# Paired output copies, k's swapped parity by DMA, and a bank for each group of turned probabilities in a two-layer transformer kernel

## The edit

Outputs of two units are written to the two halves of bank O, and one copy of 128 x 512 replaces two of 128 x 256. The four `kO` transposes, their copies and the four smaller GpSimd additions that fed them are gone; instead two DMAs of 256 KB for each token tile copy the transposed k between the partition halves (`swap_halves`). `q_tok` and `k_tok` hold one token tile instead of two, `prob` has 8 buffers instead of 6, `probT` 6 instead of 4. Each group of turned probabilities has a bank and a copying engine of its own in a table. The order of nearly all work on the four engines is written anew, the first output projection takes 4 pairs early instead of 6, and the loads of the second expert matrix are split around `swap_halves(1)` and `move_v(1)`.

```diff
-NP_, NPT = 6, 4
+NP_, NPT = 8, 6
-EARLY_PAIRS = 6
+EARLY_PAIRS = 4
+EARLY_WE2 = 3
+TURNED = {
+    0: ("O", "D"), 2: ("T1", "A"), 4: ("M", "A"), 6: ("T1", "A"), 8: ("T1", "A"), 9: ("T0", "A"), 10: ("T0", "A"),
...
+}
...
-        k_tok = sb("k_tok", [P, NT, NJ, 3, DK])
+        q_tok, k_tok = [sb(n, [P, H, DK]) for n in ("q_tok", "k_tok")]
...
-        def output_of(u):
+        def output_of(n):
...
+            if n < N0 // 2:
+                t, j = n // 2, n % 2 * 4
+                return oT[:, j:j + 4, t * P:(t + 1) * P], ps_o[:, :].rearrange("p (a q) -> p a q", a=4)
...
+            def swap_halves(t):
+
+                sp.wait_ge(emptied["kT", t], 1)
+                sp.wait_ge(emptied["kT", t + 2], 1)
+                for s in range(2):
+                    half, other = slice(s * DK, (s + 1) * DK), slice((1 - s) * DK, (2 - s) * DK)
+                    sp.dma_start(k1[half, t, 1, :, :, :], k1[other, t, 0, :, :, :]).then_inc(k_swapped[t], 16)
...
+            swap_halves(0)
             move_v(0)
 
             sp.wait_ge(s_ready, 2 * N0)
             sp.wait_ge(pv_done, N0)
             sp.dma_start(we1[:, :, :], t_in["We1"].rearrange("e d f -> d e f")).then_inc(we1_loaded, 16)
-            for e in range(E):
-                sp.dma_start(we2[:, e, :, :], t_in["We2"][e].rearrange("(f p) d -> p f d", p=P)).then_inc(we2_loaded, 16)
+            load_we2(range(EARLY_WE2))
+            swap_halves(1)
             move_v(1)
+            load_we2(range(EARLY_WE2, E))
...
                         after("kT", tile_of(u) + 2 * f)
-                        after("kO", tile_of(u) + 2 * f)
+                    pe.wait_ge(k_swapped[tile_of(u)], 32)
...
+            def turn_probs(k):
+
+                o, blocks = banks[TURNED[k][0]], 2 * keys_of(k // 2) // P
+                for n in (k, k + 1) if blocks == 2 else (k,):
+                    pe.wait_ge(norm_ready, n + 1)
...
             def outputs(u):
...
+                o = ps_o[:, u % 2 * T:(u % 2 + 1) * T]
+                after_copy(2 * u)
+                if keys_of(u) > P:
+                    after_copy(2 * u + 1)
+                if u >= 2 and u % 2 == 0:
+                    after_outputs(u // 2 - 1)
...
 (TensorE's order, from kT of tile 1 on)
+            turn("kT", 3)
+            after_copy(17)
+            outputs(8)
+            outputs(9)
+            after_copy(19)
+            turn_probs(22)
+            after("q", 3)
+            turn("qT", 1)
+            after_copy(20)
+            turn_probs(23)
+            after("v", 1)
+            turn("qT", 3)
+            after_copy(21)
+            place()
+            outputs(10)
+            after("kT", 1)
+            after("qT", 1)
+            scores(12)
...
+            out_projection1(0)
...
+            outputs(12)
...
+            def copy_output(n):
+                dve.wait_ge(pv_done, 2 * n + 2)
+                dve.tensor_copy(*output_of(n)).then_inc(o_copied, 1)
...
 (GpSimd, rotate)
+                if t:
+
+                    pool.wait_ge(emptied[name + "T", m - 1], 1)
+                dst = (q_tok if name == "q" else k_tok)[:, NJ * f:NJ * f + NJ, :].rearrange("p (j b) d -> p j b d", b=2)
                 pool.tensor_tensor(dst, c, s, ALU.add).then_inc(rotated, 1)
-                if name == "k":
-                    pool.tensor_tensor(k_tok[:, t, 4 * f:4 * f + 4, 0, :], c[:, :, 1, :], s[:, :, 1, :], ALU.add).then_inc(rotated, 1)
```

More of the change, by code:

```diff
@@ L77, in engines_of @@
     return TASKS[name, m][1]
-def rotations(name, m):
-    return sum(1 + (n == "k") for n, _ in ROTATED[:ROTATED.index((name, m))]) + 1
 def tile_of(u):
@@ L180, in build @@
         we1_loaded, we2_loaded, out_stored = sem("we1_loaded"), sem("we2_loaded"), sem("out_stored")
-        v_left, v_moved = [[sem(f"{n}{t}") for t in range(NT)] for n in ("v_left", "v_moved")]
+        v_left, v_moved, k_swapped = [[sem(f"{n}{t}") for t in range(NT)] for n in ("v_left", "v_moved", "k_swapped")]
         v_dram = nc.dram_tensor("v_scratch", (T, HD), F32, kind="Internal").ap()
@@ L195, in build @@
         norm_ready = sem("norm_ready")
-        t_copied = [sem("t_copied_even"), sem("t_copied_odd")]
+        t_copied = {k: sem(f"t_copied{k}") for k in TURNED}
         pv_done, o_copied = sem("pv_done"), sem("o_copied")
@@ L479, in scores @@
                             t, n = h // HPT, h % HPT
-                            last = pe.matmul(o[:, a * T:(a + 1) * T], q1[rows, t, n, :, :].rearrange("p j t -> p (j t)"),
-                                             k1[rows, t, n, :, :, :].rearrange("p e j t -> p (e j t)"), start=True, stop=True)
+                            last = pe.matmul(o[:, a * T:(a + 1) * T].rearrange("p (e c) -> p e c", e=2),
+                                             q1[rows, t, n, :, :].rearrange("p j t -> p (j t)"),
+                                             k1[rows, t, :, n, :, :].rearrange("p e j t -> p e (j t)"), start=True, stop=True)
                         if a == 1:
                             last.then_inc(s_ready, 1)
[L485 to L495, removed]
-            def outputs(u):
-                after_copies(u)
-                if u:
-                    after_outputs(u - 1)
+            def turn_probs(k):
+                o, blocks = banks[TURNED[k][0]], 2 * keys_of(k // 2) // P
+                for n in (k, k + 1) if blocks == 2 else (k,):
+                    pe.wait_ge(norm_ready, n + 1)
+                    for b in range(blocks):
+                        at = (n - k) * T + b * P
+                        last = pe.transpose(o[:, at:at + P], prob[:, n % NP_, b * P:(b + 1) * P], ident[:, :])
+                last.then_inc(t_ready, 1)
+            def outputs(u):
+                o = ps_o[:, u % 2 * T:(u % 2 + 1) * T]
[4 more added lines that the diff above has]
+                    after_outputs(u // 2 - 1)
                 if u < N0:
@@ L537, in _ @@
             transpose_x(0)
+            project_qk0("Q", 0)
             project_qk0("K", 0)
-            project_qk0("Q", 0)
+            after("xT", 0)
+            project_qk0("K", 1)
             project_qk0("Q", 1)
+            after("K", 0)
+            scores(0)
+            after("Q", 1)
             after("Q", 0)
-            scores(0)
-            project_qk0("K", 1)
-            after("K", 0)
+            scores(1)
+            project("V", 0)
+            after("K", 1)
+            project_qk0("K", 2)
             project_qk0("Q", 2)
[L546 to L549, removed]
+            after_exps(0)
+            project_qk0("Q", 3)
+            after("V", 0)
             project_qk0("K", 3)
+            after("K", 2)
+            project("V", 1)
+            after("Q", 3)
             scores(2)
+            scores(3)
+            after("V", 1)
+            project("V", 3)
             after("Q", 2)
[L553 to L558, removed]
             project("V", 2)
             after("K", 3)
+            turn_probs(0)
             threshold()
-            scores(3)
             scores(4)
-            after("V", 0)
+            after("V", 2)
+            turn_probs(2)
+            scores(5)
+            after_copy(0)
             outputs(0)
-            turn_probs(1)
-            after("threshold", 0)
[L568 to L573, removed]
+            outputs(1)
+            after("V", 3)
+            turn_probs(4)
+            after_copy(2)
+            turn_probs(6)
+            scores(6)
+            after_copy(6)
+            turn_probs(8)
+            after("threshold", 0)
+            turn_probs(9)
             outputs(2)
[L575 to L578, removed]
             outputs(3)
@@ L599, in _ @@
-            after("xT", 1)
-            turn_probs(7)
-            after("k", 0)
-            project("v", 2)
-            after("k", 2)
[L604 to L612, removed]
-            after("v", 0)
-            turn("kT", 2)
-            after("q", 2)
-            turn("qT", 0)
-            after_copies(7)
@@ L618, in _ @@
-            turn("kO", 2)
-            after("kT", 2)
-            transpose_x(2)
-            after("out", 1)
-            turn("qT", 2)
-            after("xT", 2)
-            project("k", 1)
-            after("kO", 2)
-            project("k", 3)
-            after("v", 2)
-            project("v", 1)
-            after("kO", 0)
-            after("qT", 2)
-            scores(8)
-            after("qT", 0)
-            after("v", 1)
-            scores(9)
-            after("kT", 0)
-            logits()
@@ L637, in _ @@
-            after("k", 3)
-            turn("kO", 1)
-            turn("kT", 1)
-            after_exps(16)
-            project("q", 1)
-            after("k", 1)
-            project("q", 3)
-            after_exps(18)
-            project("v", 3)
-            after("logit", 0)
-            turn("kT", 3)
-            after("q", 1)
-            scores(10)
-            after("v", 3)
-            scores(11)
-            after("kT", 3)
-            turn("qT", 1)
-            after("kT", 1)
```

(360 more changed lines are left out.)

174 lines of the change are left out of this document (66 added, 108 removed), and 26 rows, old and new, of tables (TASKS, TURNED).

## The program it belongs to

```python
xn = _layernorm(x)
x = x + attn0(xn) + xn @ ternary(w).T * alpha + bias   # attn0: causal, softmax(q k^T * sqrt(64))
xn = _layernorm(x)
x = x + attn1(xn) + moe(xn)
...
# attn1: the projection is cut into heads by a plain reshape
q = q.reshape(B, N_HEADS, N, HEAD_DIM)     # from (B, N, N_HEADS * HEAD_DIM)
q, k = apply_rope(q), apply_rope(k)
w = softmax(q @ k^T / sqrt(HEAD_DIM)); out = (w @ v).reshape(B, N, N_HEADS * HEAD_DIM) @ wo.T
# moe: top-1 router over 8 experts, 32 slots each, gelu between the expert's two matrices
```

## The kernel as it stood

| | before |
|---|---|
| median of 3 runs (lowest to highest) | 103.16 us (100.12 to 104.43) |
| profiled execution: its time | 99.29 us |
| span of its slowest core on the page | 97.2 us |
| spans of the 8 cores | 95.2 to 97.4 us |
| granted TensorE clock | 1.00 on all cores |
| PE busy | 90.0 us (93%) |
| VectorE / ScalarE / GpSimd busy | 65.7 / 62.3 / 56.0 us |
| DMA | 11.96 MB |

### Its profile

One profiled execution on the slowest core, in us unless ns is written; L12 is line 12 of the kernel. 1 busy time (PEld: TensorE's weight loads), 2 busy tenths in 40 slices (PEclk: granted clock), 3 DMA queues, 4 the chain that ended last, 5 costly groups with the idle time before them and its releaser, 6 DMA issues.

```text
span 97.2 us, 2394 instructions; the slowest of 8 cores (95.2 to 97.4 us)
## 1 busy us (share of the span) xinstructions
PE 90.0 (93%) x820; PEld 74.4 (76%) x820; DVE 65.7 (68%) x225; ACT 62.3 (64%) x196; POOL 56.0 (58%) x63
## 2 busy tenths in 40 slices
PE   5978998999999989999989999979999959999990
PEld 5947888867777968879867878858977947489990
DVE  0365877899799552966539988899799763074531
ACT  5218699999997993070672899995982768900000
POOL 0203595699996949998506999944742963300000
PEclk9999999999999999999999999999999999999999
DMA  1997799992000000005246899999912500000001
GB/s 53 146 247 263 213 316 349 292 288 67 0 0 0 7 0 0 0 7 216 63 114 119 118 326 297 313 242 221 304 64 79 119 18 0 0 0 7 0 0 54
DMA packets 13531, 11.96 MB, mean 123 GB/s; under 512 B 1104, under 2 KB 10448, under 8 KB 13520
## 3 DMA queue, kind: packets, MB, share of 16 engines
q1 hardware_dynamic: 13520, 11.82, 44.2%
HBM read 10.64 MB, written 1.18 MB: 122 GB/s over the span
## 4 chain that ended last, share of the span: by engine, by line
PE 46%; SPq 23%; DMA 20%; issue 3%; DVE 2%; ACT 2%; POOL 1%
SPq L260 15%; DMA v_scratch<-w_raw 11%; PE ps_S L475 7%; SPq L251 7%; PE ps_T L494 7%; DMA w_raw<-in_w_dram 6%; PE ps_O L511 5%; PE ps_M L275 5%; PE ps_O L521 4%; PE ps_S L275 3%; DMA v<-v_scratch 3%; PE ps_T L275 2%; PE ps_S L530 2%; PE ps_S L438 2%; PE ps_O L530 2%
## 5 line engine op out<-in xcount | busy, mean ns | idle before, releaser
L1194 POOL TENSOR_TENSOR prob<-prob,rinv 128x512 f32<-128x512 f32 (+1 forms) x32 | 29.3, 933 | 12.1 <-DVE rinv L837 12.1
L1061 ACT ACTIVATE prob<-ps_S,nmax 128x256 f32<-128x256 f32 (+1 forms) x64 | 28.3, 479 | 3.5 <-DVE nmax L832 3.5
L494 PE MATMUL ps_T<-ident,prob 128*128 128x128 f32 x112 | 15.3, 277 | 0.1
L1061 ACT ACTIVATION_READ_ACCUMULATOR prob<-ps_S,nmax 128x1 f32 x64 | 15.3, 239 | 0.0
L1069 ACT ACTIVATE probT<-ps_T 128x512 f32<-128x512 f32 x18 | 11.1, 626 | 6.2 <-PE ps_T L494 6.1
L1185 POOL TENSOR_TENSOR w_split<-w_raw,w_split 128x512 fp32r<-128x512 f32 (+1 forms) x11 | 11.7, 1083 | 5.7 <-ACT w_split L1030 5.7
L494 PEld LDWEIGHTS ps_T<-ident,prob 128*128 128x128 f32 x112 | 12.3, 140 | 2.3 <-issue 1.4
L830 DVE CUSTOM_DVE_ANT_0 ps_S<-ps_S,mask 128x128 f32<-128x128 f32 (+1 forms) x32 | 10.6, 386 | 1.4 <-PE ps_S L475 1.3
L832 DVE TENSOR_REDUCE nmax<-ps_S 128x2 f32<-128x512 f32 x16 | 10.5, 677 | 0.3 <-PE ps_S L480 0.3
L521 PE MATMUL ps_O<-probT,v 128*64 128x128 f32 x128 | 8.8, 278 | 1.2 <-DMA v<-v_scratch 1.2
L1030 ACT ACTIVATE w_split<-w_raw 128x512 fp32r<-128x512 f32 x12 | 7.4, 652 | 3.5 <-DMA w_raw<-in_w_dram 3.5
(11 more groups left out here) (170 smaller groups left out, 164.6 us busy)
## 6 DMA issues: line engine op xcount, KB each, us to landing
w_raw<-in_w_dram SPq DMA_DIRECT2D x12, 256.0 KB, 6.5
we<-in_We_dram SPq DMA_DIRECT2D x1, 2048.0 KB, 12.4
we<-in_We_dram SPq DMA_DIRECT2D x8, 256.0 KB, 7.8
v_scratch<-w_raw SPq DMA_DIRECT2D x2, 512.0 KB, 5.2
v<-v_scratch SPq DMA_DIRECT2D x16, 64.0 KB, 2.7
w_out<-in_lin_dram SPq DMA_DIRECT2D x1, 512.0 KB, 8.5
w_out<-in_wo_dram SPq DMA_DIRECT2D x1, 512.0 KB, 8.4
cos_k<-in_cos_k_dram SPq DMA_DIRECT2D x1, 256.0 KB, 5.3
```

The lines of the kernel that those rows point to most:

```text
L494: last = pe.transpose(o[:, n * P:(n + 1) * P], src[:, n * P:(n + 1) * P], ident[:, :])
L1061: ins = act.activation(p[:, a * keys:(a + 1) * keys], o[:, a * keys:(a + 1) * keys], ACT.Exp, bias=nm[:, a:a + 1], scale=-1.0 if u < N0 el ...
L1194: pool.tensor_tensor(pv, pv, rinv[:, k % NP_, :].unsqueeze(2).broadcast_to([P, 2, keys]), ALU.mult).then_inc(norm_ready, 1)
```

## Timing with the edit

Run time went up by 4.4%.

The change made the kernel slower: 105.64 us (median of 4 runs, 104.43 to 106.63) against 102.28 us for the kernel before beside it (4 runs, 100.12 to 104.43), a ratio of 1.0437 with a 95% interval from 1.0277 to 1.0597. The profiled execution took 105.35 us; its slowest core, core 0, spans 103.5 us, where the slowest of the kernel before, core 0 too, spanned 97.4 us.

A forecast was written before the change was run, and what follows sets the result against it. TensorE was taken as the bound; 1.8 us of turns plus 1 to 1.5 us of waits, less up to 0.5 us of DMA, gave about 2.8 of 97.2 us. Forecast 98.9 us, between 97.3 and 100.4; range 96.3 to 102.0.

The forecast's parts named there:

- the price of the DMA: Copy of k between partition halves, 512 KB per tile: 2.94 us, hidden behind 4.8 us of TensorE work, at most 0.5 us showing.
- the strongest way to the other side: Both half-swaps queue behind other traffic, take 7.55 us, stall scores 3 to 3.5 us each: about 105.5 us; slower given 0.12.
- The work taken off TensorE: Four kO turns removed from TensorE, each four transposes of 0.44 us: 1.8 us gained together.
- The waits to be won: TensorE's old waits, above all between 60 and 70 us, and core 3's wait for v through DRAM: 1 to 1.5 us gained.
- The clock: TensorE's granted clock, read as 1.00 in the stretches of the second attention where TensorE was taken to bound the kernel.

## Looking back

### Why the prediction was wrong

**The main cause.** The copy of k between the partition halves for the second token tile came onto the path. TensorE waited for it for 0.5 to 3.2 us by core, and on three of the eight cores its clock then fell from the 2.4 GHz level to 1.2 GHz for part of the next scores (3.58 us for two tiles, 2.00 us on a core without the fall). On the slowest core the DMA took 7.74 us. The kernel's time is that of its slowest core, so the longest of the eight waits counts. With the scores of that tile no longer waiting for the DMA (they leave out k's other parity) the kernel took 1.0165 of the kernel before, and with TensorE's turns put back for that tile 1.0188, where the change as made took 1.0437.

**The step that failed: the price of the DMA.** The forecast took 2.94 us for it, from a copy of 512 KB of v to DRAM on an empty queue, held that against 4.8 us of work on TensorE that would hide it, and let half a microsecond show. The work was there: on core 3 it lasted 6.0 us, from the end of the last turn at 64.5 us to 70.5 us. But the price was 5.1 to 7.7 us on the path, behind 0.6 us for ScalarE's copy and 0.5 us of issue, which the forecast left out. Even on a quiet queue, in the first tile, the DMAs between the halves took 3.9 to 4.6 us, so a row of another DMA of the same size was no measure for this one. That price would still have been hidden: with v's copy held back behind the DMA, the two cores on which it took 4.0 and 4.4 us did not wait for it. What came onto the path is what it took beyond that, and holding v's copy back left it at up to 8.2 us. For tile 1 about half a megabyte of expert weights, in the one core where it was worked out, still went through the same engines; that they are the reason is likely by this, but no run held them back. The prediction had named this stall, at 7.55 us, as the strongest way to the other side, for both tiles with 3 to 3.5 us each, and had taken the smaller price. It came in one tile only, so that the 105.5 us given for it lies beside the measured 105.64 us partly by luck.

**The work taken off TensorE.** The forecast took 1.8 us for four turns of 0.44 us. That held: on core 3, which spans 97.2 us in both kernels, TensorE was busy for 90.0 us before and 88.3 us after:

```profile
PE 88.3 (91%) x804; PEld 73.3 (75%) x804; DVE 62.8 (65%) x216; ACT 62.5 (64%) x193; POOL 53.6 (55%) x59
```

But a core of equal span with 1.7 us less work has 1.7 us more idle time, so none of it reached the end even where the DMA's wait was only 0.5 us.

**The waits to be won.** The forecast wanted 1 to 1.5 us from old waits. They did go: the 0.7 us for VectorE's copy of turned q and the wait for v on its way through DRAM. What it left out is that a wholly new order of work brings waits of its own: 1.3 us for the second layernorm (0.3 us before), which VectorE applies behind a copy and a reciprocal, 0.6 us for free score banks and 0.3 us for a copy of turned probabilities. Moving the layernorm ahead alone took its wait to 0.4 us, and the kernel took 103.00 us against 99.47 us, still a loss, as one core of its profile waited 3.5 us for the DMA. Without the DMA's wait and with the layernorm ahead the kernel took 100.76 us against 100.52 us, both in single runs without an interval. A core at the full clock then spanned 0.25 us more than in the kernel before (medians), where without the DMA's wait alone it had spanned 0.85 us more. So the layernorm's wait is likely a part of the remaining 1.7 to 1.9%; that the new waits are all of it is not shown.

**The clock.** The forecast counted on a granted clock of 1.00 throughout. Filling the wait with products kept it there, and the kernel still took 1.0496 of the kernel before, with slowest cores of 101.5 to 102.4 us at the full clock. The clock's fall is a consequence that adds on some cores, not the cause. On the slowest core of the kernel as changed it added 1.6 us in the scores behind the DMA. That core had come to the DMA 2.2 us late already, after a fall of its clock at the start, in which the DMA has no part.

### What to carry to other kernels

When a DMA takes over work of the engine that bounds a kernel, its latency has to be hidden by that engine's own work, measured on the same kind of transfer and with the queue as it is at that moment; with eight cores it is the slowest core's transfer that counts. A big load that is issued just ahead on the same queue is likely part of its price, as the transfers here suggest. And a kernel whose whole order is rewritten should be checked wait by wait against the old one, since 1 or 2 us of removed work go quickly into new idle time.

### What the runs showed of the hardware

A DMA of 256 KB between the partition halves took 3.9 to 4.6 us on a quiet queue in the first tile, over all cores and runs, though a copy of 512 KB to DRAM took 2.94 us on one core of the kernel before. With loads ahead of it, and v's copy held back, the longer of the second tile's two took 4.0 to 8.2 us by core in one execution. In the longest one most of the 16 DMA engines had been idle for 3 us when it landed.

Waits of similar length did not all bring the clock down. After waits of 1.8, 2.1 and 3.2 us in the kernel after, the granted clock fell to 0.83 in the 10 us around them; after 1.7 us on another core it stayed at 1.00, and so it did after 2.0 us on one core of the run with the layernorm moved ahead and after 1.9 us on one core of the run with v's copy held back. Between 50 and 60 us it fell to 0.83 on one core each of the kernel after, of the run that filled the wait and of the run with the layernorm moved ahead, though no single wait of TensorE from 48 to 61 us was longer than 0.4 us there. Core 0 of the kernel after, which was no busier (9.12 of 10 us, against 9.11 and 9.12), stayed at 1.00.

The clock also fell at the start, to 0.72 between 6 and 12 us, on the three cores of the kernel after that waited 0.8, 1.0 and 2.1 us for the identity matrix to land, and on one to three cores in four of the six experiments, but on none in the profile of the kernel before. The DMAs that precede it are the same in both kernels. Other executions do not point to the new order as its reason: with TensorE's turns put back 8 of 32 cores had a mean clock below 0.99, against 7 of 32 in the kernel before on the same chip, and with the scores not waiting 2 of 24, against 3 of 48. These means do not say where in the kernel the clock fell.
